# Layer 1 of a graph network: edge vectors and slot numbers read by VectorE from a PSUM bank instead of SBUF

### Which function is being tuned?

```python
y0 = x0 @ W_l1_0 * a * inv0                       # node features, 64 scalars
y1 = einsum('nuc,uv->nvc', x1, W_l1_1) * a * inv1 # 32 vectors of 3
h = silu(edge_attr_16 @ fc_W1 / sqrt(16))
w_a, w_b, w_c, w_d = split(h @ fc_W2 / sqrt(64))  # 64, 64, 32, 32 per edge
ys0, ys1 = y0[edge_src], y1[edge_src]             # gathers
e0, e1 = edge_attr_4[:, :1], edge_attr_4[:, 1:]   # the edge vector
mid_a = w_a * ys0 * e0
mid_d = w_d * einsum('euc,ec->eu', ys1, e1) / sqrt(3)
mid_b = (w_b * ys0)[:, :, None] * e1[:, None, :]
mid_c = (w_c * e0)[:, :, None] * ys1
z0 = zeros.at[edge_dst].add(concat(mid_a, mid_d)) / sqrt(10)
z1 = zeros.at[edge_dst].add(concat(mid_b, mid_c)) / sqrt(10)
x = layernorm(x + C_S * s + C_X * (z @ W_l2))     # s: own features @ W_sc
```

### What was edited?

In layer 1 alone ScalarE copies the edge vectors of each group (128 x 32 elements) from ysb to PSUM bank 6, one group ahead, once the dots of the group before are made. It copies the 16 slot numbers to the same bank once. VectorE then builds sel from the slot numbers and edge vectors in PSUM and multiplies gath with the edge vectors in PSUM. The two sums that made dots from gy become one reduction over three elements. Layer 0 keeps its form.

```diff
-DOTS = 3
+        self.dots = 3 if n == 0 else 2
...
+        y_ps = bank[6][:, 0:4 * TILES].rearrange("p (t c) -> p t c", c=4)
+        slot_ps = bank[6][:, 4 * TILES:4 * TILES + SLOTS]
...
# ScalarE, edge_act
+            def y_in(g):
+
+                act.wait_ge(e["loaded"][g.b], g.slot_count(32))
+                if g.has(-1):
+                    act.wait_ge(e["dots"], g.times(L.dots, 1 - L.dots))
+                nc.scalar.activation(y_ps, ysb[:, g.b], ACT.Copy).then_inc(e["y"], 1)
+
...
             def body(g):
+                if g.has(1) and not L.deep:
+                    y_in(g.plus(1))
                 if g.has(-1):
                     evac(g.plus(-1))
...
+            if not L.deep:
+
+                act.wait_ge(nb[0]["base"], PAIR * BLOCKS)
+                nc.scalar.activation(slot_ps, c_(C_SLOT, SLOTS), ACT.Copy)
+                y_in(G(None, 0))
             hidden1(G(None, 0))
...
# VectorE
+        def sum_xyz(out):
+            return nc.vector.tensor_reduce(out, gy[:, :, :].rearrange("p t (c u) -> p t u c", c=3), AXX, ALU.add)
...
# prep
+                    if not L.deep:
+                        dve.wait_ge(e["y"], g.times(1, 1))
+                    slots = c_(C_SLOT, SLOTS) if L.deep else slot_ps
                     step(nc.vector.tensor_tensor(
                         sel[:, d, :, NB - 1, :], rel[:, :].unsqueeze(2).to_broadcast([P, TILES, SLOTS]),
-                        c_(C_SLOT, SLOTS).unsqueeze(1).to_broadcast([P, TILES, SLOTS]), ALU.is_equal))
+                        slots.unsqueeze(1).to_broadcast([P, TILES, SLOTS]), ALU.is_equal))
...
                         sel[:, d, :, NB - 1, :].unsqueeze(2).to_broadcast([P, TILES, NB - 1, SLOTS]),
-                        ysb[:, b].unsqueeze(3).to_broadcast([P, TILES, NB - 1, SLOTS]), ALU.mult))
+                        (ysb[:, b] if L.deep else y_ps).unsqueeze(3).to_broadcast([P, TILES, NB - 1, SLOTS]), ALU.mult))
...
# dot
-                    vector_times_y(gath[:, g.b], ysb[:, g.b]).then_inc(e["dots"], 1)
+                    vector_times_y(gath[:, g.b], ysb[:, g.b] if L.deep else y_ps).then_inc(e["dots"], 1)
                 else:
-                    dve.wait_ge(e["dots"], g.times(DOTS, k))
-                    (sum_xy if k == 1 else sum_z)(dots[:, g.b % 2]).then_inc(e["dots"], 1)
+                    dve.wait_ge(e["dots"], g.times(L.dots, k))
+                    add = sum_xyz if not L.deep else sum_xy if k == 1 else sum_z
+                    add(dots[:, g.b % 2]).then_inc(e["dots"], 1)
...
# body: where dot(after, q - 2) follows products 2 and 3
-                        if q == 3:
+                        if q == 3 and L.deep:
                             dot(after, 2)
```

More of the change, by code:

```diff
@@ L345, in build @@
                 "l1", "h1", "l2", "h2", "w", "prods", "scattered", "evac_b", "evac", "prep", "dots",
-                "projected", "z", "combined", "zsum", "stored", "tick", "done",
+                "projected", "z", "combined", "zsum", "stored", "tick", "done", "y",
                 "turn", "g_gathered", "added", "acc_zeroed")}
@@ L1077, in prods @@
                 if q == 0:
-                    dve.wait_ge(e["dots"], g.times(DOTS, DOTS))
+                    dve.wait_ge(e["dots"], g.times(L.dots, L.dots))
                 dve.wait_ge(e["w"], g.times(PAIRS, q + 1))
@@ L1166, in edge_dve @@
             prep(first, 1)
-            for k in range(DOTS):
+            for k in range(L.dots):
                 dot(first, k)
```

### Where does the old version spend its time?

One profiled execution on the slowest core, in us unless ns is written; L12 is line 12 of the kernel. 1 busy time (PEld: TensorE's weight loads), 2 busy tenths in 40 slices (PEclk: granted clock), 3 DMA queues, 4 the chain that ended last, 5 costly groups with the idle time before them and its releaser, 6 DMA issues.

```text
span 4183.2 us, 87271 instructions
## 1 busy us (share of the span) xinstructions
PE 3987.2 (95%) x21614; PEld 2969.8 (71%) x21614; DVE 2751.3 (66%) x9433; ACT 1659.9 (40%) x4501; POOL 3077.3 (74%) x3154
## 2 busy tenths in 40 slices
PE   6999999999999999999979999999999998999997
PEld 4677777777777777777757777777777776777765
DVE  3566776767676776767646666666666666666665
ACT  4244444444444444444423333333333333333333
POOL 3777777777777777777747777777777777777774
PEclk9899999999999999999979899899899899898898
DMA  8533333333333333333323333333333333333333
GB/s 269 155 89 93 89 91 90 91 93 88 94 89 91 90 91 92 88 93 90 91 61 87 87 91 91 88 91 87 92 88 90 88 92 92 87 92 88 91 90 68
DMA packets 388405, 396.94 MB, mean 95 GB/s; under 512 B 187200, under 2 KB 320960, under 8 KB 388352
## 3 DMA queue, kind: packets, MB, share of 16 engines
q0 software_dynamic: 150528, 257.10, 24.5%
q1 hardware_dynamic: 220976, 112.64, 10.7%
q10 hardware_dynamic: 16848, 26.60, 1.8%
HBM read 331.60 MB, written 64.43 MB: 95 GB/s over the span
## 4 chain that ended last, share of the span: by engine, by line
PE 48%; POOL 31%; issue 14%; DMA 4%; DVE 2%; ACT 1%; POOLq 0%; SPq 0%; ACTq 0%; DVEq 0%
PE bank L781 47%; POOL gath L492 31%; DMA gath<-f,ints 2%; DMA ysb<-in_y 1%; DVE prod L1004 0%; DMA xT<-in_xT 0%; ACT two L756 0%; DVE prod L1007 0%; DVE stats L1042 0%; PE bank L803 0%; DVE prod L1001 0%; PE bank L804 0%; SPq L366 0%; POOLq L130 0%; DVE dots L993 0%
## 5 line engine op out<-in xcount | busy, mean ns | idle before, releaser
L492 POOL DMA_INDIRECT gath<-f,ints x3136 | 3041.3, 970 | 1004.7 <-issue 968.5
L781 PEld LDWEIGHTS bank<-sel,prod 128*128 128x128 f32 x12544 | 1716.4, 200 | 648.2 <-DVE prod L1007 202.8
L781 PE MATMUL bank<-sel,prod 128*128 128x64 f32 x12544 | 1662.9, 278 | 132.4 <-DVE prod L1007 112.8
L781 PE MATMUL bank<-weights,h 128*128 128x384 f32 x3136 | 1421.3, 537 | 0.0
L1001 DVE TENSOR_TENSOR prod<-bank,gath 128x256 f32<-128x256 f32 x1568 | 663.7, 423 | 817.7 <-PE bank L781 783.7
L781 PEld LDWEIGHTS bank<-weights,h 128*128 128x128 f32 x3136 | 521.9, 199 | 362.4 <-issue 244.1
L988 DVE TENSOR_TENSOR gy<-gath,ysb 128x768 f32<-128x768 f32 x392 | 376.4, 960 | 419.5 <-DMA gath<-f,ints 418.9
L664 ACT ACTIVATE zsum<-bank 128x161 f32<-128x161 f32 x392 | 119.6, 305 | 1123.8 <-PE bank L781 1118.8
L1004 DVE TENSOR_TENSOR prod<-bank,gath 128x192 f32<-128x192 f32 x1568 | 545.0, 348 | 0.0
L576 ACT ACTIVATE h<-bank 128x512 f32<-128x512 f32 x588 | 351.1, 597 | 432.3 <-PE bank L781 423.7
L781 PE MATMUL bank<-ea,weights 32*128 32x512 f32 x784 | 452.8, 658 | 8.0 <-DMA ea<-in_ea 4.6
(11 more groups left out here) (76 smaller groups left out, 2505.7 us busy)
## 6 DMA issues: line engine op xcount, KB each, us to landing
gath<-f,ints POOLq DMA_INDIRECT x3136
acc<-zsum SPq DMA_DIRECT2D x392, 80.5 KB
rows_in<-acc SPq DMA_DIRECT2D x98, 161.0 KB, 2.6
ea<-in_ea SPq DMA_DIRECT2D x196, 64.0 KB
xn<-in_x SPq DMA_DIRECT2D x14, 560.0 KB, 4.8
f<-two ACTq DMA_DIRECT2D x14, 560.0 KB, 5.2
base<-base SPq DMA_DIRECT2D x14, 560.0 KB
xT<-base SPq DMA_DIRECT2D x49, 160.0 KB, 2.9
```

The costliest lines, as they stand in the source:

```text
L492: nc.gpsimd.indirect_dma_start(g_out, None, f_dram[l][:, :], bass.IndirectOffsetOnAxis(ap=idx, axis=0)).then_inc(done, 16)
L781: return nc.tensor.matmul(out, lhsT, rhs, start=start, stop=stop)
```

### How fast was the old version?

| | |
|---|---|
| time, median of 3 runs | 4187.66 us (4181.45 to 4190.38) |
| profiled execution | 4185.06 us, span 4183.2 us |
| TensorE busy | 3987.2 us, 95% |
| TensorE weight loads | 2969.8 us, 71% |
| GpSimd busy | 3077.3 us, 74% |
| VectorE busy | 2751.3 us, 66% |
| ScalarE busy | 1659.9 us, 40% |
| chain that ended last | TensorE 48%, GpSimd 31%, issue 14% |
| granted TensorE clock, mean | 0.943 |

### What did the forecast say?

The prediction took GpSimd issuing its gathers to bound layer 1. Shorter gathers would save 41 us at most; 34 us was taken because small two-input operations and node-block work stay, giving 4154 us, range 4138 to 4180.

### What happened to the run time?

The kernel now needs 0.81% less time.

The changed kernel takes 4154.61 us (median, 4151.91 to 4157.2), the kernel before beside it 4187.32 us: ratio 0.9919, 95% interval 0.9907 to 0.993. That is 33 us less. The profiled execution has a span of 4152.6 us (before 4183.2).

A forecast was written before the change was run, and what follows sets the result against it.

The forecast's parts named there:

- What sets the pace: Layer 1: GpSimd issuing its gathers is the bound, 1.276 us for each gather and 10.2 us per group of eight.
- The prediction's reason: Layer 1: 784 gathers busy 761.2 us and 238.9 us of idle time together fill the 1000 us stretch.
- its other one: Layer 1: GpSimd's idle time between gathers is nearly all "issue", none of it put down to another compute engine.
- The main cause: Layer 1: gathers beginning inside a VectorE operation with two SBUF inputs take 1.17 and 1.21 us, beside one input 0.95.
- The size: Layer 1: (0.971 - 0.945) x 1568 gathers gives 41 us saved at most, of which 34 us is taken.
- the two-input operations that stay: Layer 1: rel, slot_col, carry and the work on node blocks keep their form, so 34 us is taken, not 41.
- the undisturbed gather: Layer 1: a gather that nothing holds up takes 0.94 to 0.95 us; the sum uses 0.945.
- The low end of the range: Whole kernel: 4138 us, the fastest time in the forecast range of 4138 to 4180 us.
- The sums: Layer 1: a single-input reduction replaces two sums of about 0.42 us, removing second SBUF inputs; VectorE pays 0.1 us more.
- The other side: Layer 1, ScalarE: the copy ahead of the evacuation adds 0.3 us x 196 groups = 59 us, 4247 us; slower 0.07.

### Why was the prediction right?

Forecast were 4154 us, 0.8% less than before; measured were 4154.6 us, ratio 0.9919.

**What sets the pace.** The prediction said that GpSimd, issuing gathers back to back, bounds layer 1. It does, before and after. The prediction's reason, that gathers and idle time add up to the whole stretch (761.2 + 238.9 us), proves nothing by itself, as this is so for every engine; its other one, that almost none of the idle time is put down to another engine, points the right way. What shows it is that every gap between two gathers of layer 1 is one of about 0.305 us and none is longer than 0.32 us, before and after, so that GpSimd never waits for another engine, TensorE with its changing clock included. A VectorE operation of 0.95 us more per group, one of whose inputs is in PSUM, left the time where it was (ratio to the kernel before 0.9915, without it 0.9919). That rules VectorE's busy time out as the bound.

**The main cause.** A gather that begins while VectorE runs an operation with two SBUF inputs takes longer; the change took the second SBUF input away from the product gy and from both operations that build sel. The busy time of all 3136 gathers fell from 3041.3 to 3009.2 us, 32.1 us, beside 33 us of measured time, and from the first gather of layer 1 to the last it is 1964.4 us instead of 1997.8, 33.4 us less. The proof that the memory is the cause: with the very same copies, waits and reduction, but the copies in SBUF, the kernel took 0.9996 of the time before and a mean gather of layer 1 took 969 ns, where the changed kernel has 948. And the other way round: an extra product per group from two SBUF tiles took 17 us more (medians; 20 by the ratios) than the same product from SBUF and PSUM, which cost nothing that shows.

The gathers' busy time accounts for every variant: in the profiled executions what it lost or saved is, to within 3 us, what the span lost or saved.

| variant | gathers, busy us | less than before | span, less than before | ratio measured |
|---|---|---|---|---|
| before | 3041.3 | | | 1 |
| changed | 3009.2 | 32.1 | 30.6 | 0.9919 |
| two sums instead of the reduction | 3007.0 | 34.3 | 34.5 | 0.9919 |
| copies in SBUF | 3042.9 | -1.6 | -3.7 | 0.9996 |
| extra product, two SBUF inputs | 3022.3 | 19.0 | 21.9 | 0.9962 |
| extra product, one from PSUM | 3005.2 | 36.1 | 33.2 | 0.9915 |

**The size.** The prediction took the excess of the mean gather over an undisturbed one, (0.971 - 0.945) x 1568 = 41 us, and kept back 7 us for the two-input operations that stay. Two of its terms were off, in opposite directions, so that 34 us came so close to the measured 33 by luck. Next to nothing stays: the gathers that begin in resid and place are long by 0.9 us in 2000 us, and those that begin in rel, slot_col and carry are not long at all. On the other side the undisturbed gather was taken too short: the median is 946 ns before and 949 ns in the changed kernel, 3 ns x 1568 = 5 us. It is 949 ns in the unchanged layer 0 of that execution too, and 946 in all four variants, so it is no cost of the change. The low end of the range, 4138 us, is 50 us below the kernel before; no term pays for more than the 41 us that the prediction called the most.

**The sums.** The prediction counted the reduction with a single input among what helps. No help shows: with the two sums put back the ratio is 0.9919, the same, and the gathers that began in them were long by only 2.4 us in 2000, too little for these runs to tell from nothing. The reduction takes 1.02 us for the 0.84 us of the two sums (0.427 and, in the row below of the kernel before, 0.414), so VectorE pays 0.18 us per group, not 0.1; off the path this costs nothing.

```profile
L993 DVE TENSOR_TENSOR dots<-gy 128x256 f32<-128x256 f32 x98 | 40.6, 414 | 0.0
```

**The other side.** The prediction's rival was that ScalarE's copy delays the evacuation behind it, for up to 59 us. The copy takes 0.195 us, and its wait is for gy of the group before, not for the finished dots as the prediction and the description of the change put it. ScalarE still idles 370.6 us of 1000 in front of one eviction (368.2 before), and VectorE waited for the copy 4.3 us in 1000. None of it reached GpSimd.

**Which inputs collide.** The Trainium skill, page "SBUF — State Buffer", section "Who interferes with whom", says that VectorE with two SBUF inputs contends with a GpSimd instruction that reads SBUF, and that with at most one, outside its two-port modes, it does not. The products of this case agree on both: 59 of 65 gathers that began in a two-input product were long, none of 57 in the same product with one input from PSUM. A gather here is an indirect DMA whose row numbers lie in SBUF (ints). Whether place, a comparison of one SBUF tile with a column in SBUF, holds gathers by its second input or by its form was not tried.

The Trainium skill, page "SBUF — State Buffer", section "Summary: rules for kernel authors", says that of two such instructions the second to issue is blocked until the first finishes. The measurement bears that out one way only. A gather that began with 0.81 us of gy left took 0.67 us more than 0.95, one with 0.67 us of such a product left took 0.53 more, one with 0.39 left 0.26 more. By the unrounded durations each of the 223 long gathers that began in such a product, in three kernels, is held for what is left, less 0.11 to 0.13 us. The other way it does not hold: of 196 products gy before the change 181 began during a gather, and they took 0.991 us at most, 0.958 on average, where one with an input in PSUM takes 0.951.

### What carries over to other kernels?

Where GpSimd issues indirect gathers without a pause, look at the distribution of one gather's duration, not at its mean alone: a median of 946 ns with a maximum of 1724 is a sign that something holds some of them up, and the timelines of both engines side by side name the operation. An idle PSUM bank and an engine with slack can take the second SBUF input away from VectorE's operations. Pieces of such a change are best tried alone: here the copy's place in PSUM made the gain, and the merged sum added none that shows.

### What did the runs show that was not expected?

The delay moves to whatever two-input operation the gathers happen to meet. With the copies in SBUF and the two sums merged, gy held 23.1 us instead of 9.2 and the product for sel 10.2 instead of 15.5, and the total of the long gathers stayed (37.6 against 37.4 us per 2000). So a count of which operation delays how many gathers does not say what removing one of them brings; the count of the kernel before gave 2.9 us to the sums, and with the copies in SBUF merging them left the total where it was.

The shares of the chain that ended last move without the time. It reads, for the changed kernel and then for the variant with an extra product from PSUM:

```profile
PE 57%; POOL 25%; issue 11%; DMA 3%; DVE 2%; ACT 1%; POOLq 0%; ACTq 0%; DVEq 0%; SPq 0%
```

```profile
PE 49%; POOL 30%; issue 14%; DMA 3%; DVE 2%; ACT 1%; POOLq 0%; ACTq 0%; SPq 0%; DVEq 0%
```

Both take 0.992 of the time before, and in both GpSimd is busy or in its gap all through layer 1. A higher share of TensorE in the chain did not mean that TensorE had become the bound. In layer 0, which the change leaves alone, gathers that begin in the two sums, the comparison for sel and resid are long as well, by 30.7 us over 1336 gathers of the kernel before; whether the same change would pay there was not tried.
